# The last stage of an AdaLN block split into a mixer pass, a scatter of tokens by expert, and a pass over sorted tiles

### What is the reference?

```python
h = _layernorm(x) * (1 + ca) + sa
x = x + ga * attn(h)            # convolution, then y + mlp(rmsnorm(y))
h = _layernorm(x) * (1 + cb) + sb
x = x + gb * ffn(h)
# attn, second half
y = y @ out_proj_w.T + u
zm = rmsnorm(y, post_norm_w)
mlp = gelu(zm @ l1_w.T) * (zm @ l2_w.T) @ l3_w.T      # 128 -> 336 -> 128
return y + mlp
# ffn
top1 = argmax(softmax(xf @ gate_w.T))                 # two experts
masked = xf[None] * one_hot(top1).T[:, :, None]
h = relu(einsum('end,edh->enh', masked, w1) + b1)     # 128 -> 512, each expert
routing_output = (einsum('enh,ehd->end', h, w2) + b2).sum(axis=0)
shared = relu(xf @ sw1 + sb1) @ sw2 + sb2
return routing_output + shared
```

### Which lines change?

The last stage becomes two. The first, a mixer pass, works in 20 steps for 16 groups, with the parts of five groups in flight (lags 0 to 4). Its results of a token (the normalised row h2, the residual row x1, the gain row gb, the token's number and its expert) form a row of 386 words in one of four row sets in SBUF. The router score is now a product and a sum on VectorE, and its sign becomes a position: tokens of expert 1 go to the front of a DRAM array, the others to its back. Positions come from prefix counts by small matmuls, and GpSimd writes each group with four indirect DMAs of 128 rows.

The second pass reads 17 tiles of 512 sorted rows. Each tile runs the shared expert and one routed expert (8 chunks up and 8 down in place of 12 and 12), picked by copying its weights with a register offset. The tile in which the experts meet is read twice, once for each. GpSimd works out the destinations and scatters the finished rows to the output with four indirect DMAs for a tile; rows that belong to the other expert go to 512 spare rows behind the output. Inputs are fetched two tiles ahead. In the mixer the gate ga is multiplied into the MLP's last weights on GpSimd. The splitting of the up weights' low parts moves from GpSimd to VectorE.

The added lines at the core of the diff (removed lines and set-up left out):

```diff
+        def mixer(engine, step, first=4):
+            for s in range(first):
+                step(s, s % 4)
+            with engine.Fori(first // 4, NG // 4) as h:
+                for i in range(4):
+                    step(h * 4 + i, i, True)
+            for s in range(NG, NG + 4):
+                step(s, s % 4)
+        def experts(engine, step):
+            step(0, 0, False, True)
+            with engine.Fori(0, STEPS // 2 - 1) as h:
+                step(h * 2 + 1, 1, True, True)
+                step(h * 2 + 2, 0, True, True)
+            step(STEPS - 2, 1, True, True)
+            step(STEPS - 1, 0, True, False)
...
+            def part(t, parity, prev, more):
+                def hidden(k):
+                    bias = W("up_b")[:, k:k + 1] if k < HC else extra_now[:, k - HC:k - HC + 1]
+                    if k in DVE_RELU:
+                        act.wait_ge(S["hid_dve"], t * len(DVE_RELU) + DVE_RELU.index(k) + 1)
+                        act.activation(ring(hid_hi, k), ring(hid, k), ACT.Copy).then_inc(S["hid_hi_s"], 1)
+                        return
+                    if k == HC:
+                        act.wait_ge(S["pick_down"], t + 1)
+                    act.wait_ge(S["ffn_mm"], t * CHUNKS + k + 1)
+                    if prev or k >= RING:
+                        act.wait_ge(S["down_mm"], t * CHUNKS + k - RING + 1)
+                    act.activation(ring(hid, k), UB[k % 4][:, :], ACT.Relu, bias=bias)
+                    act.activation(ring(hid_hi, k), UB[k % 4][:, :], ACT.Relu, bias=bias).then_inc(S["hid_hi_s"], 1)
+                hidden(0)
+                if prev:
+                    result(t - 1)
+                for k in range(1, CHUNKS - 1):
+                    hidden(k)
+                if more:
+                    high_of_input(t + 1)
+                hidden(CHUNKS - 1)
+            def result(t):
+                act.wait_ge(S["down_mm"], (t + 1) * CHUNKS)
+                act.wait_ge(S["pick_down"], t + 1)
+                act.activation(ffoT[:, :], bank[3][:, :], ACT.Identity, bias=extra_now[:, HC:HC + 1]).then_inc(S["ffoT_s"], 1)
+            def high_of_input(t):
+                act.wait_ge(S["trX"], t + 1)
+                act.activation(h2T[0][:, :], bank[1][:, :], ACT.Copy).then_inc(S["h2T_hi"], 1)
+            high_of_input(0)
+            experts(act, part)
+            result(STEPS - 1)
...
+            def step(s, q, loop=False):
+                def gated(n):
+                    dve.wait_ge(S["up_mm"], (s - 2) * LB + 2 * n + 2)
+                    dve.wait_ge(S["gelu_s"], (s - 2) * FFC + n + 1)
+                    m = mlp[:, n * GT:(n + 1) * GT]
+                    dve.tensor_tensor(m, UB[(2 * n + 1) % 4][0:FW, :], m, ALU.mult).then_inc(S["mlp_s"], 1)
+                def x1_half(b):
+                    x1 = row_part(rows[(q - 2) % 4], ROW, X1, X1 + P)
+                    js = slice(b * SQT, (b + 1) * SQT)
+                    dve.wait_ge(S["l3_mm"], (s - 2) * SEQ + b + 1)
+                    dve.tensor_tensor(x1[:, js, :], L3B[b][:, :].rearrange("p (j c) -> p j c", c=P)[:, js, :],
+                                      xg[:, :].rearrange("p (j c) -> p j c", c=P)[:, js, :], ALU.add).then_inc(S["x1_s"], 1)
+                    dve.wait_ge(S["x1_s"], (s - 2) * SEQ + b + 1)
+                    for j in range(b * SQT, (b + 1) * SQT):
+                        i = dve.bn_stats(stats[:, 6 * j:6 * j + 6], x1[:, j, :])
+                    return i
+                h2 = row_part(rows[(q - 3) % 4], ROW, 0, P)
+                sb_cb = mod3[(q - 3) % 2]
+                if has(s, 0, loop):
+                    dve.wait_ge(yx2_in[q % 2], loaded(s, q % 2, 32))
+                    wait(dve, "outp", s)
+                    dve.tensor_tensor(yx[:, :], y_now[q % 2][:, :], x2_now[q % 2][:, :], ALU.mult).then_inc(S["yx_s"], 1)
+                if has(s, 2, loop):
+                    dve.wait_ge(mod3_in[q % 2], loaded(s - 2, q % 2, 16))
+                    dve.wait_ge(S["y2_s"], s - 1)
+                    dve.tensor_tensor(tiles(xg[:, :]), tiles(group(s - 2)), per_sequence(mod3[q % 2], 0, 3), ALU.mult).then_inc(S["gay_s"], 1)
+                    gated(0)
+                if has(s, 4, loop):
+                    dve.wait_ge(S["pre_s"], s - 3)
+                    dve.wait_ge(S["back_s"], s - 3)
+                    wait(dve, "base_s", s - 4)
+                    if has(s, 6, loop):
+                        for j in range(TILES):
+                            dve.wait_ge(sorted_out[j], 16 * (s - 5))
+                    dve.scalar_tensor_tensor(pos[q % 2][:, :], bank[3][:, 0:TILES], base[q % 2][:, :], back[:, :], ALU.add, ALU.add).then_inc(S["pos_s"], 1)
+                    dve.tensor_tensor(base[1 - q % 2][:, :], bank[3][:, TILES:TILES + 1], base[q % 2][:, :], ALU.add).then_inc(S["base_s"], 1)
+                if has(s, 0, loop):
                     dve.wait_ge(S["outp"], s + 1)
+                    dve.tensor_tensor(group(s), bank[2][:, :], group(s), ALU.add).then_inc(S["y2_s"], 1)
+                if has(s, 3, loop):
+                    dve.wait_ge(S["xhat_s"], s - 2)
+                    dve.tensor_tensor(tiles(cent[:, :]), tiles(cent[:, :]), per_sequence(sb_cb, 1, 3), ALU.mult).then_inc(S["h2a_s"], 1)
+                if has(s, 2, loop):
+                    gated(1)
+                if has(s, 3, loop):
+                    dve.wait_ge(S["h2a_s"], s - 2)
+                    dve.tensor_tensor(h2.rearrange("p (b q) c -> p b q c", b=SEQ), tiles(cent[:, :]), per_sequence(sb_cb, 2, 3), ALU.add).then_inc(S["h2_s"], 1)
+                if has(s, 2, loop):
+                    gated(2)
+                if has(s, 3, loop):
+                    p3 = product[:, :].rearrange("p (j c) -> p j c", c=P)
+                    dve.wait_ge(S["h2_s"], s - 2)
+                    dve.tensor_tensor(p3, h2, gate_row[:, :].rearrange("p (o c) -> p o c", o=1).to_broadcast([P, TILES, P]), ALU.mult).then_inc(S["prod_s"], 1)
+                    dve.wait_ge(S["prod_s"], s - 2)
+                    dve.reduce_sum(score[:, :], p3, axis=mybir.AxisListType.X).then_inc(S["score_s"], 1)
+                if has(s, 2, loop):
+                    if has(s, 6, loop):
+                        for j in range(TILES):
+                            dve.wait_ge(sorted_out[j], 16 * (s - 5))
+                    dve.wait_ge(S["xg_s"], s - 1)
+                    x1_half(0)
+                if has(s, 3, loop):
+                    e = marks[:, TILES:2 * TILES]
+                    dve.wait_ge(S["score_s"], s - 2)
+                    dve.tensor_scalar(e, score[:, :], 0.0, None, ALU.is_gt).then_inc(S["marks_s"], 1)
+                    dve.tensor_scalar(row_part(rows[(q - 3) % 4], ROW, MARK, MARK + 1)[:, :, 0], score[:, :], 0.0, None, ALU.is_gt)
+                    hold(dve, "marks_s", s - 2)
+                    dve.scalar_tensor_tensor(back[:, :], e, 0.0, from_end[:, ds((s - 3) * TILES, TILES)], ALU.is_equal, ALU.mult).then_inc(S["back_s"], 1)
+                if has(s, 1, loop):
+                    dve.wait_ge(S["zT_hi"], s)
+                    low_part(zT, "zT_lo")
+                if has(s, 2, loop):
+                    x1_half(1).then_inc(S["bn2"], 1)
+                    hold(dve, "bn2", s - 1)
+                    for j in range(TILES):
+                        i = dve.bn_aggr(mv[:, 2 * j:2 * j + 2], stats[:, 6 * j:6 * j + 6])
+                    i.then_inc(S["mvar2"], 1)
...
+            dve.wait_ge(S["base_s"], NG)
+            dve.tensor_scalar(flags[:, :], C("first"), base[NG % 2][:, :], None, ALU.is_le).then_inc(S["flags_s"], 1)
+            dve.wait_ge(S["flags_s"], 1)
+            dve.tensor_scalar(other[:, :], flags[0:1, :], -1.0, 1.0, ALU.mult, ALU.add).then_inc(S["table_s"], 1)
+            dve.scalar_tensor_tensor(tile_at[:, :], flags[0:1, :], float(GT), C("before")[0:1, :], ALU.mult, ALU.add).then_inc(S["table_s"], 1)
+            dve.wait_ge(S["table_s"], 2)
+            def pick(t, of, done):
+                at = block_at(1) + of * hidden
+                here = slice(of * hidden, (of + 1) * hidden)
+                e = dve.value_load(other[0:1, ds(t, 1)], min_val=0, max_val=1)
+                if of:
+                    dve.tensor_copy(extra_now[:, :], extra[:, ds(e * (HC + 1), HC + 1)])
+                dve.tensor_copy(pick_hi[:, here], w_hi[:, ds(e * EXPERT + at, hidden)])
+                dve.tensor_copy(pick_lo[:, here], w_lo[:, ds(e * EXPERT + at, hidden)]).then_inc(S[done], 1)
+            def low_of_hidden(t, k):
+                dve.wait_ge(S["hid_hi_s"], t * CHUNKS + k + 1)
+                dve.tensor_tensor(ring(hid_lo, k), ring(hid, k), ring(hid_hi, k).bitcast(F32), ALU.subtract).then_inc(S["hid_lo_s"], 1)
+            def low_of_input(t):
+                dve.wait_ge(S["h2T_hi"], t + 1)
+                low_part(h2T, "h2T_lo")
+            def result(t, parity):
+                dve.wait_ge(S["trO"], t + 1)
+                dve.wait_ge(rest_sem[parity], loaded(t, parity, 16))
```

(203 more changed lines are left out.)

658 lines of the change are left out of this document (277 added, 381 removed).

### What does the profiler show before the change?

How to read it: one execution, slowest core, us unless ns; L and a number is a source line. 1 busy time by engine, 2 the same in 40 slices (tenths; PEclk the granted TensorE clock), 3 DMA queues, 4 the chain that set the end, 5 groups by cost and what they waited for, 6 DMA issues and landing times.

```text
span 650.0 us, 11171 instructions
## 1 busy us (share of the span) xinstructions
PE 591.7 (91%) x3062; PEld 423.7 (65%) x3062; DVE 507.9 (78%) x1079; ACT 396.5 (61%) x913; POOL 231.7 (36%) x249
## 2 busy tenths in 40 slices
PE   1499999989255999999999999999999999999997
PEld 0244454447144777777877778777777877778775
DVE  4888888621325898988889898898988889898884
ACT  5378778751231675756656665575756657665565
POOL 1445545410220434414245241434414245241430
PEclk9999999999657999999999999999999999999999
DMA  7866777629612012031110202112031111202001
GB/s 182 251 197 224 233 222 218 231 70 304 227 46 74 0 42 66 24 89 48 41 58 30 67 30 80 48 40 65 24 89 48 41 55 34 67 29 82 16 0 32
DMA packets 57184, 60.54 MB, mean 93 GB/s; under 512 B 2560, under 2 KB 48464, under 8 KB 57040
## 3 DMA queue, kind: packets, MB, share of 16 engines
q1 hardware_dynamic: 52784, 54.05, 27.5%
q10 hardware_dynamic: 4384, 6.29, 2.8%
HBM read 47.47 MB, written 12.86 MB: 93 GB/s over the span
## 4 chain that ended last, share of the span: by engine, by line
PE 81%; DMA 6%; DVE 5%; ACT 3%; issue 3%; POOL 1%; SPq 0%; ACTq 0%; DVEq 0%; POOLq 0%
PE bank L993 32%; PE bank L1011 20%; PE bank L924 11%; PE bank L1063 6%; PE bank L914 6%; DMA convolved<-stage 3%; PE bank L1028 2%; PE bank L947 2%; DVE hid_lo L346 1%; PE bank L971 1%; DMA modulation<-xv 1%; DMA mod<-modulation 1%; DVE hid L732 1%; DMA toep_front<-wmod 1%; DVE res L670 0%
## 5 line engine op out<-in xcount | busy, mean ns | idle before, releaser
L346 DVE TENSOR_TENSOR hid_lo<-hid,hid_hi 128x512 fp32r<-128x512 f32 x176 | 150.3, 861 | 26.0 <-ACT hid_hi L527 23.8
L526 ACT ACTIVATE hid<-bank,w_sb 128x512 f32<-128x512 f32 x112 | 76.9, 686 | 77.4 <-PE bank L993 71.5
L924 PE MATMUL bank<-hT,win_taps 128*128 128x512 f32 (+2 forms) x192 | 88.5, 597 | 0.0
L993 PE MATMUL bank<-h2T_hi,w_hi 128*128 128x512 f32 x208 | 86.1, 414 | 1.6 <-DVE h2T_lo L735 1.5
L993 PE MATMUL bank<-h2T_lo,w_hi 128*128 128x512 f32 x208 | 82.6, 397 | 0.0
L993 PE MATMUL bank<-h2T_hi,w_lo 128*128 128x512 f32 x208 | 82.6, 397 | 0.0
L1011 PE MATMUL bank<-hid_hi,w_down_hi 128*128 128x512 f32 x192 | 80.3, 418 | 0.9 <-DVE hid_lo L346 0.3
L828 POOL TENSOR_SCALAR rstd<-mv 128x4 f32<-128x4 f32 x32 | 7.2, 225 | 202.4 <-DVE mv L684 202.4
L527 ACT ACTIVATE hid_hi<-bank,w_sb 128x512 fp32r<-128x512 f32 x112 | 76.4, 682 | 0.0
L1011 PE MATMUL bank<-hid_lo,w_down_hi 128*128 128x512 f32 x192 | 75.4, 393 | 0.0
L1011 PE MATMUL bank<-hid_hi,w_down_lo 128*128 128x512 f32 x192 | 75.0, 391 | 0.0
(11 more groups left out here) (117 smaller groups left out, 1176.5 us busy)
## 6 DMA issues: line engine op xcount, KB each, us to landing
toep_middle<-filter SPq DMA_DIRECT2D x8, 1024.0 KB, 6.7
toep_front<-filter SPq DMA_DIRECT2D x6, 1024.0 KB, 6.9
mod<-modulation SPq DMA_DIRECT2D x16, 384.0 KB, 3.5
mod<-modulation SPq DMA_DIRECT2D x16, 256.0 KB, 4.2
gate_rows<-stage ACTq DMA_DIRECT2D x16, 256.0 KB, 4.0
convolved<-stage SPq DMA_DIRECT2D x16, 256.0 KB, 5.4
xin<-x SPq DMA_DIRECT2D x16, 256.0 KB, 2.8
x_now<-gate_rows SPq DMA_DIRECT2D x16, 256.0 KB, 3.3
```

The lines of the kernel that those rows point to most:

```text
L346: engine.tensor_tensor(ring(hid_lo, k), ring(hid, k), ring(hid_hi, k).bitcast(F32), ALU.subtract).then_inc(S["lo_pool" if k in LO_POOL els ...
L526: act.activation(ring(hid, k), UB[q % 4][:, :], ACT.Relu, bias=bias)
L924: i = pe.matmul(by_sequence(dst[:, :])[:, :, lag:], win_taps[:, at:at + P], by_sequence(h[:, :])[:, :, 0:length - lag], start=lag == 0, st ...
L993: i = pe.matmul(dst, w[:, column:column + width], x[:, :], start=first, stop=last)
```

### What were the times without the change?

| | |
|---|---|
| time before, median of 3 | 651.43 us (650.78 to 652.14) |
| the profiled execution's time / its span | 651.84 us / 650.0 us |
| PE, DVE, ACT, POOL busy over the span | 591.7, 507.9, 396.5, 231.7 us |
| busy in 330 to 598 us (268 us of the last stage): PE, DVE, ACT, POOL | 267.42, 237.74, 172.82, 96.74 us |
| share of PE in the chain that ended last | 81% |
| granted TensorE clock in 205 to 212 us, in 212 to 598 us | 0.67, 1.00 |

### What did the forecast say?

VectorE was taken to bound the last stage in place of TensorE. Start 181, set-up 3, mixer 220, hand-over 12, tiles 255 and output 5 sum to 676 us, taken as 674 us, range 630 to 716 us.

### Did it help?

The edit cost 15.9% of the run time.

| | before | after |
|---|---|---|
| time, median | 651.22 us | 757.26 us |
| ratio, 95% interval | | 1.159 (1.155 to 1.163) |
| span of the profiled execution | 650.0 us | 755.8 us |
| first VectorE pass of the last stage (yx, once in a group), start | 178.0 us | 177.4 us |
| its sixteenth and last, start | 597.3 us | 386.2 us |

What follows compares the result with a forecast made beforehand.

Steps and rivals of the forecast that it cites:

- TensorE no longer sets the end: Last stage: TensorE's own work falls to about 9 us a mixer group and 12.1 us a tile, so it stops bounding.
- VectorE does: Last stage: VectorE sets the end, with 10.4 us of passes, statistics and marks in a full mixer step.
- The mixer pass, put at 220 us: First new stage: twelve full steps of about 13 us, waits included, and eight partial ones of 8 us give 220 us.
- GpSimd's scatter as a cost of the mixer: Mixer step: four added scatters on GpSimd are among the waits that make VectorE's 10.4 us about 13 us.
- The tile, put at 15 us: Second pass: 12 us and more of VectorE work, estimated at 15 us because of queue order; 17 times, 255 us.
- The lower clock: Mixer: a lower granted TensorE clock after idle time would add to the forecast; no size given.
- The end, put at 5 us: After the last tile: 5 us of output.
- The hand-over, put at 12 us: Between mixer and tiles: 12 us to drain the scatter and load the first tile.
- The strongest way to the other side: Tiles at TensorE's 13 us, mixer steps at VectorE's 11 us: 610 us; any gain over 0.2% had chance 0.31.
- The kernel before was put at 27 us a step: Old last stage: TensorE's 93 split matmuls, back projection and small ones take 27 us a group, sixteen times.
- set-up and start: Before the mixer pass: the stage starts near 181 us, plus 3 us of extra set-up.

### Why was the prediction right in its direction and wrong in its size?

The measured cause of the slowdown: each of the two new passes is a closed chain of waits through engines that work their queues in order, and TensorE stands idle, or runs at a lower clock, while a result goes round. Before, TensorE worked 267.42 of 268 us, and a step took 28.0 us. After, a full mixer step takes 15.4 us and a tile 16.7 us, although TensorE's own work, its matmuls at the full clock, is by estimate about 9 and 12 us in them. Two edits that drop no work gave 98 of the 106 us back: one changes the order in two queues, the other hands two relus of a tile from VectorE to ScalarE. That before the other half of the work filled TensorE's waits is inferred from its 267.42 of 268 us; no run interleaves the two passes again.

- "TensorE no longer sets the end": right. It is busy 143 of 197 us in the mixer pass, much of that at a lower clock, and 227 of 263 us in the tile pass.
- "VectorE does": wrong as to what bounds. VectorE was busy 129 of 197 us and 159 of 263 us. It is on the chain, but so are ScalarE, GpSimd and TensorE in turn; no engine's work sets the pace.
- The mixer pass, put at 220 us with twelve full steps of 13 us and eight partial ones of 8 us, took 265 us. This is the largest mis-sized term, 45 us: the full steps took 15.4 us each (29 us of it), the eight partial ones 10 us each (16 us of it). The step that failed was to add VectorE's passes and an allowance for waits, instead of following one result round. VectorE's work was sized right (129 us in 197 us are 10.1 us a step, for 10.4 us); the waits were not. Statistics of VectorE at the end of a step go to GpSimd's root (1.68 us), to ScalarE's normalisation (1.65 us), which stood in ScalarE's queue ahead of the last two GELUs; VectorE's products wait for those, the back projection waits for the products (2.9 us at the lower clock), and the statistics wait for it. That groups of different age are in flight does not open this loop, since the order within each queue ties one group to another. With the normalisation placed behind the GELUs on ScalarE and behind the products on VectorE the kernel took 724.9 us and a full step 13.3 us.
- GpSimd's scatter as a cost of the mixer: small. One plain store in place of four indirect DMAs took 9.5 us off the whole and left a full step at 15.3 us; with the loop shortened it took 9.4 us off and left the step at 13.3 us. The gain lies outside the full steps, most of it ahead of the first tile.
- The tile, put at 15 us, took 16.7 us; 285 and not 255 us for 17. The mechanism (relu 3 on VectorE, high part on ScalarE, low part on VectorE, behind the second pick) was right. The missing part was the clock: after the idle time at the end of a tile nine matmuls of TensorE follow each other at 0.43 and not 0.23 us, for 3.7 us, ahead of the output pass that the chain waits for. With the idle time filled by unused matmuls the tile took 15.4 us and the kernel 735.0 us. That this is so near the 15 us is in part luck: they were put as 12 us of VectorE's work and 3 us of waits, and the work measured about 10 us (159 of 263 us, by 16.7 us). With all relus on ScalarE the tile took 12.5 us, at a granted clock of 1.00, and the kernel 690.4 us.
- The lower clock was named for the mixer and left out of the sum. It cost 22 us in the tile pass by the run with the unused matmuls. In the mixer (granted 0.83) no run isolates it. An estimate from the chain's rows: the back projection's first half took 2.79 or 2.93 us there and 1.34 us at the full clock, and in every second step its other half and four transposes (2.18 and 0.85 us for 1.23 and 0.66 us) are on the chain too, so it cost 1.5 to 2.7 us of a step of 15.4 us. In the tile pass the clock came back when the idle time was filled, so in the mixer too it is probably a part of the loop's price and not a cause beside it; that is not shown there.
- The end, put at 5 us, took 15 us: the last tile's destinations are computed only once the tile before is stored, and then four scatters of 0.95 to 1.03 us with gaps of 0.3 us follow, and their landing. The hand-over, put at 12 us, took 13 us.
- The strongest way to the other side had tiles at TensorE's pace, 13 us, and mixer steps at VectorE's, 11 us, for 610 us. With both edits the tile took 12.5 us, but the kernel still 659.0 us, because the full mixer step stayed at 13.3 us and the partial steps and the end were longer than put.
- The kernel before was put at 27 us a step and took 28.0 us; the forecast of the new stage does not rest on it.

The balance, as forecast and as measured, rounded: set-up and start 184 and 177, mixer 220 and 265, hand-over 12 and 13, tiles 255 and 285, end 5 and 15 us; the sums are 676 and 756 us.

What stays open: how much of the mixer's 13.3 us a step, after its loop was shortened, is the lower clock (0.91 there; by the rows six matmuls took 2.69 us where six at the pace of those behind them take 1.4 us, so 1.3 us is an estimate), and whether another order could reach TensorE's 9 us.

### What carries over to other kernels?

Taking a third of the feed-forward matmuls off the bounding engine pays only if the rest still keeps it busy. Interleaved stages can hide each other's round trips, and here each of the split stages paid for its own. Before a split, follow one result through each engine's queue until it meets itself; that loop, not the largest busy time, is the period. If a lone instruction from another group stands ahead of a short one that the bounding engine needs (here a normalisation ahead of a GELU), move it behind; and where a pass shared out to a second engine adds a round trip (here a relu), take it back. These two edits were worth 32 and 67 us. Steps in which the pipeline fills and empties cost more than their share of the work: 10 us each here, beside 15.4 us for a full one.

### What did the runs show of the hardware?

- The clock: TensorE ran at about half its speed (0.43 us from matmul to matmul for 0.23 us) for 3.7 us in a tile, after idle times of 1.1 and 1.0 us, and the granted clock of the tile pass was 1.00 when these gaps were filled. The Trainium skill, page "TensorE: Matmul & The Clock Gate", section "Part 1: The HAM clock gate", describes such a gate with a half-rate level that follows how busy the array was; the trace agrees with the two levels and their order.
- Sharing between VectorE and GpSimd: the same row pass of 128x512 took 1.15 us while a two-input GpSimd pass ran beside it (GpSimd until 315.97 us, VectorE from 315.36 to 316.51 us) and 0.69 us in the run with the later norm, at 315.13 us, where GpSimd had no such pass beside it; in the mean that run has 0.95 us. The low parts of the hidden chunks fell from 865 to 689 ns in the mean when GpSimd's passes left their stage. The Trainium skill, page "SBUF — State Buffer", section "Who interferes with whom", says that a VectorE instruction with two SBUF inputs contends with a GpSimd instruction that reads SBUF, over ports that one of them holds alone. The trace agrees in the main: from the end of GpSimd's pass to the end of VectorE's are 0.54 us, nearly a whole pass.
- An indirect DMA of 128 rows occupied GpSimd 0.96 us in the median for rows of 1544 bytes and 0.95 to 1.35 us for rows of 512 bytes, and 0.30 us passed between two of them; they landed 7.7 and 2.2 us after issue in the median. The last group's landed in 2.7 us, with the mixer's other traffic gone.
- The root of 128x8 values took 1.68 us on GpSimd, of 128x4 values 1.02 us in the kernel before.
